# Gated cross-attention and FFN block: second FFN product spread over the next group's attention

## What was changed

The two stages become one. The 16 sequences form four teams of four. A team goes through its attention steps (five: the first makes only scores, the last only finishes), then through the first FFN product of its 512 tokens ("up", 16 chunks). Its second FFN product ("down") is cut into 32 units of four matmuls, which are placed between the pieces of the next team's attention steps: 9, 5, 5, 5 and 8 of them in the five steps. The last team's 32 units stand at the end. The transposes of q and k and the scores of the next team's first sequence are placed inside the up phase.

Scores become 16 products of a 32-row tile of q against the 32 rows of keys of one group, 128 columns each; each key group has its own PSUM bank, and k_diag is gone. The score banks also take the transposed probabilities, so the scores of one sequence wait for the copies of the one before. probs, q_t, k_t and qk_normed have one buffer where they had two.

W1 is split once (ScalarE the rounded half, VectorE the remainder). W0 no longer fits: its pairs of chunks are loaded and split on VectorE again for each team, in a ring of two, so 32 times 1,024 columns where it was 8 times. The Gelu result of a whole team is kept in float16, and GpSimd unpacks it to float32r in 16 chunks of 512 columns a team, in place of ScalarE. x and the context go through rings, and each sequence is normalised and transposed for the FFN in its own step.

The core of the diff:

```diff
+def units_after(j):
+    return ((0, 0, 9), (1, 1, 3), (1, 1, 3), (1, 1, 3), (1, 1, 6))[j]
...
+        w0_raw = sb("w0_raw", [P, W0_RING, KC, 2 * P])
+        w0_hi = sb("w0_hi", [P, W0_RING, KC, 2 * P], FP32R)
+        w0_lo = sb("w0_lo", [P, W0_RING, KC, 2 * P], FP32R)
+        w_out = sb("w_out", [P, PER_GROUP, D])
+        x_ring = sb("x_ring", [P, X_RING, D])
+        ctx_ring = sb("ctx_ring", [P, CTX_RING, KV])
+        hidden16 = sb("hidden16", [P, FC, TOKENS], FP16)
+        hidden = sb("hidden", [P, HIDDEN_RING, CHUNK, P], FP32R)
...
+            def load_w0(p):
+                if p >= W0_RING:
+                    sp.wait_ge(w0_split, p - W0_RING + 1)
+                c = p % PAIRS
+                view = w0_t[:, c * 2 * P:(c + 1) * 2 * P].rearrange("(k p) c -> p k c", p=P)
+                sp.dma_start(w0_raw[:, p % W0_RING, :, :], view).then_inc(w0_landed[p % W0_RING], 16)
...
+            def unpack_hidden(team, chunks):
+                for c in chunks:
+                    t, part = c // CHUNKS, c % CHUNKS
+                    if t == 0:
+                        pool.wait_ge(hidden_rounded, FC * team + CHUNK * (part + 1))
+                    used = TILES * CHUNKS * team + c - HIDDEN_RING + 1
+                    if used > 0:
+                        pool.wait_ge(chunk_summed, used)
+                    nc.gpsimd.tensor_copy(hidden[:, c % HIDDEN_RING, :, :],
+                                          hidden16[:, CHUNK * part:CHUNK * (part + 1), t * P:(t + 1) * P])\
+                        .then_inc(hidden_ready, 1)
...
+            def split_w0(p):
+                u = p % W0_RING
+                dve.wait_ge(w0_landed[u], 16 * (p // W0_RING) + 16)
+                if p >= W0_RING:
+                    dve.wait_ge(hidden_summed, 2 * (p - W0_RING) + 2)
+                nc.vector.tensor_copy(w0_hi[:, u, :, :], w0_raw[:, u, :, :]).then_inc(w0_hi_done, 1)
+                dve.wait_ge(w0_hi_done, p + 1)
+                nc.vector.tensor_tensor(w0_lo[:, u, :, :], w0_raw[:, u, :, :], w0_hi[:, u, :, :].bitcast(FP32),
+                                        ALU.subtract).then_inc(w0_split, 1)
...
+                first, last = PAIRS * team + W0_RING, PAIRS * (team + 1)
+                if team + 1 < TEAMS:
+                    nxt = TILES * (team + 1)
+                    split_w0(first)
+                    normalise(nxt + 1)
+                    moments(nxt + 2)
+                    for p in range(first + 1, last):
+                        if team == 0:
+                            split_w1_lo(p - first - 1)
+                        split_w0(p)
+                    if team == 0:
+                        split_w1_lo(W1_PARTS - 3)
+                    mask_and_max(nxt, range(GROUPS))
+                    if team == 0:
+                        split_w1_lo(W1_PARTS - 2)
+                        split_w1_lo(W1_PARTS - 1)
+                    split_w0(last)
...
+            def scores(f):
+                pe.wait_ge(q_copied, f + 1)
+                pe.wait_ge(k_copied, f + 1)
+                if f:
+                    pe.wait_ge(probs_copied_dve, 2 * f)
+                    pe.wait_ge(probs_copied_act, 2 * f)
                 for n in range(PER_GROUP):
                     for g in range(GROUPS):
+                        rows = slice(g * HD, (g + 1) * HD)
+                        last = nc.tensor.matmul(ps_scores[g][:, n * P:(n + 1) * P], q_t[rows, n * P:(n + 1) * P],
+                                                k_t[rows, :], start=True, stop=True)
+                last.then_inc(scored, 1)
...
-                    nc.tensor.matmul(ps_scores[n][:, :], q_t[:, c.u, n * P:(n + 1) * P], k_diag[:, c.u, :],
-                                     start=True, stop=True).then_inc(scored, 1)
...
+            def up(team, f):
+                if f == 0:
+                    pe.wait_ge(x2_copied, TILES * (team + 1))
+                if f % 2 == 0:
+                    pe.wait_ge(w0_split, PAIRS * team + f // 2 + 1)
+                if f >= 2:
+                    pe.wait_ge(hidden_rounded, FC * team + f - 1)
+                elif team:
+                    pe.wait_ge(tile_rounded, TILES * (team - 1) + 3 + f)
+                u, c = f // 2 % W0_RING, f % 2
+                for k in range(KC):
+                    for half in (w0_hi, w0_lo):
+                        last = nc.tensor.matmul(ps_ffn[f % 2][:, :], half[:, u, k, c * P:(c + 1) * P], x_t[:, k, :],
+                                                start=(k == 0 and half is w0_hi),
+                                                stop=(k == KC - 1 and half is w0_lo))
+                last.then_inc(hidden_summed, 1)
...
+            def down(team, unit):
+                t, pair = unit // UNITS, unit % UNITS
+                c = TILES * t + pair // 2
+                if pair == 0:
+                    if t < 2:
+                        pe.wait_ge(hidden_rounded, FC * team + FC - 1 + t)
+                    else:
+                        pe.wait_ge(tile_rounded, TILES * team + t - 1)
+                if pair % 2 == 0:
+                    pe.wait_ge(hidden_ready, TILES * CHUNKS * team + c + 1)
+                if team == 0 and t == 0:
+                    pe.wait_ge(w1_split, pair + 1)
+                for f in (2 * pair, 2 * pair + 1):
+                    for half in (w1_hi, w1_lo):
+                        last = nc.tensor.matmul(ps_ffn[t % 2][:, :], hidden[:, c % HIDDEN_RING, f % CHUNK, :],
+                                                half[:, f * D:(f + 1) * D], start=(f == 0 and half is w1_hi),
+                                                stop=(f == FC - 1 and half is w1_lo))
+                if pair % 2:
+                    last.then_inc(chunk_summed, 1)
...
+            def step(team, j, unit):
+                f, b = front_of(team, j), back_of(team, j)
+                def fill(unit, n):
+                    for _ in range(n if team else 0):
+                        down(team - 1, unit)
+                        unit += 1
+                    return unit
+                if f is not None and not early(f):
+                    transpose_qk(f)
+                if b is not None:
+                    transpose_probs(b)
+                    transpose_inv_sum(b, f)
+                unit = fill(unit, units_after(j)[0])
+                if f is not None and not early(f):
+                    scores(f)
+                if b is not None:
+                    apply_values(b, f)
+                unit = fill(unit, units_after(j)[1])
+                if b is not None:
+                    project(b)
+                if j >= 2:
+                    transpose_x2(b - 1)
+                unit = fill(unit, units_after(j)[2])
+                if j == TILES:
+                    transpose_x2(b)
...
+            for team in range(TEAMS):
+                unit = 0
+                for j in range(TILES + 1):
+                    unit = step(team, j, unit)
                 for f in range(FC):
+                    up(team, f)
+                    if team + 1 < TEAMS and f == EARLY_TRANSPOSE:
+                        transpose_qk(TILES * (team + 1))
+                    if team + 1 < TEAMS and f == EARLY_SCORES:
+                        scores(TILES * (team + 1))
+            for unit in range(TILES * UNITS):
+                down(TEAMS - 1, unit)
...
-            products(0)
-            with pe.Fori(1, FFN_GROUPS - 1) as group:
-                products(group)
-            last_products(FFN_GROUPS - 1)
```

More of the change, by code:

```diff
@@ L50 @@
 MASKED = -1e30
-W0_PART = 1024
-W0_PARTS = KC * F // W0_PART
+WARM_UP = 5
+X_RING = 8
+CTX_RING = 4
+PAIRS = FC // 2
+W0_RING = 2
+CHUNK = 4
+CHUNKS = FC // CHUNK
+HIDDEN_RING = 4
+UNITS = FC // 2
 W1_PART = 2
-WARM_UP = 5
 W1_PARTS = FC // W1_PART
+EARLY_TRANSPOSE, EARLY_SCORES = 11, 13
 FP32 = mybir.dt.float32
@@ L74, in sb @@
             return stack.enter_context(nc.sbuf_tensor(name, shape, dt))
[L77 to L86, removed]
+        with nc.sbuf_tensor("w1_raw", [P, FC * D], FP32) as w1_raw:
+            pass
@@ L88, in build @@
+        x_t = sb("x_t", [P, KC, TOKENS], FP32R)
+        x_normed = sb("x_normed", [P, 2, D], FP16)
+        ffn16 = sb("ffn16", [P, 2, D], FP16)
         bias0 = sb("bias0", [P, FC])
         bias1 = sb("bias1", [P, D])
[L90 to L197, removed]
@@ L200, in column @@
[L200 to L214, removed]
@@ L289, in attention, with x_tile, ctx_tile, halves_of @@
         x2_summed = sem("x2_summed")
-        class At:
-            def __init__(self, b, half, u):
-                self.b, self.half, self.u = b, half, u
-        def at(b):
-            return At(b, b // 2, b % 2) if 0 <= b < SEQS else None
-        def seq(tensor, b):
-            return tensor[:, b, :] if isinstance(b, int) else tensor[:, bass.ds(b, 1), :].rearrange("p a c -> p (a c)")
-        def steps(eng, step):
-            for b in range(2):
-                step(lambda k: at(b + k))
-            with eng.Fori(1, SEQS // 2 - 1) as i:
```

(228 more changed lines are left out.)

680 lines of the change are left out of this document (225 added, 455 removed).

## What the kernel has to compute

```python
def _L0_xattn_ref(q, k, v, q_norm_w, k_norm_w, w_out):
    q = _rms_norm(q, q_norm_w)
    k = _rms_norm(k, k_norm_w)
...
    q = q * cos + _rotate_half(q) * sin
    k = k * cos + _rotate_half(k) * sin
    qg = q.reshape(B, N_KV_HEADS, g, T, hd)
    scores = jnp.einsum('bgnqd,bgkd->bgnqk', qg, k) * scale
    scores = jnp.where(causal, scores, jnp.asarray(-1e+30, scores.dtype))
    attn = jax.nn.softmax(scores, axis=-1)
    out = jnp.einsum('bgnqk,bgkd->bgnqd', attn, v)
    out = out.reshape(B, N_HEADS, T, hd).transpose(0, 2, 1, 3).reshape(B, T, C)
    return out @ w_out.T

def _L0_ffn_ref(x, W0, bias0, W1, bias1):
    X = x.reshape(-1, H).astype(jnp.float16)
    D = jnp.dot(X.astype(jnp.float32), W0.T) + bias0
    D = jax.nn.gelu(D, approximate=False).astype(jnp.float16)
    E = jnp.dot(D.astype(jnp.float32), W1.T) + bias1
    return E.astype(jnp.float16).reshape(B, L, H)

x = x + jnp.tanh(g_xattn[0]) * _L0_xattn_ref(_layernorm(x, axis=-1), ctx_512, ctx_512, ...)
x = x + jnp.tanh(g_ffn[0]) * _L0_ffn_ref(_layernorm(x, axis=-1), ...)
```

## The kernel as it stood

| | before |
|---|---|
| median time, us | 440.12 |
| profiled execution: span, us | 437.4 |
| TensorE busy, us (share of the span) | 423.8 (97%) |
| VectorE busy | 217.2 (50%) |
| ScalarE busy | 241.0 (55%) |
| GpSimd busy | 114.3 (26%) |
| chain that ended last: first FFN product, second FFN product | 27%, 27% |

### Profiler output for the unedited kernel

How to read it: one execution, slowest core, us unless ns; L and a number is a source line. 1 busy time by engine, 2 the same in 40 slices (tenths; PEclk the granted TensorE clock), 3 DMA queues, 4 the chain that set the end, 5 groups by cost and what they waited for, 6 DMA issues and landing times.

```text
span 437.4 us, 7028 instructions
## 1 busy us (share of the span) xinstructions
PE 423.8 (97%) x1882; PEld 292.6 (67%) x1882; DVE 217.2 (50%) x946; ACT 241.0 (55%) x770; POOL 114.3 (26%) x126
## 2 busy tenths in 40 slices
PE   5799999999999999999999999999999999999995
PEld 2345555555555555567888888888888888888884
DVE  5698898989898989968700060000520001400004
ACT  1588888888888888844333343333433333433332
POOL 5566656666666666202000000000000000000002
PEclk9699999999999999999999999999999999999999
DMA  6673010101010101404400020000020000200002
GB/s 195 208 200 82 1 48 0 48 0 48 0 48 0 48 0 50 144 1 145 144 1 0 1 96 0 1 0 1 3 93 0 0 0 0 96 1 0 1 0 96
DMA packets 11553, 19.72 MB, mean 45 GB/s; under 512 B 1808, under 2 KB 3984, under 8 KB 11408
## 3 DMA queue, kind: packets, MB, share of 16 engines
q1 hardware_dynamic: 10816, 19.41, 13.8%
q10 hardware_dynamic: 720, 0.10, 0.1%
HBM read 15.31 MB, written 4.19 MB: 45 GB/s over the span
## 4 chain that ended last, share of the span: by engine, by line
PE 54%; DVE 1%; issue 0%
PE bank L911 27%; PE bank L171 27%; PE bank L146 1%; DVE x_all L861 0%; DVE ffn L856 0%
## 5 line engine op out<-in xcount | busy, mean ns | idle before, releaser
L821 ACT ACTIVATE hidden<-bank,bias 128x512 f16<-128x512 f32 x64 | 44.0, 687 | 143.9 <-PE bank L171 139.7
L446 ACT ACTIVATE probs<-probs,minus_max 128x128 f32<-128x128 f32 x256 | 98.9, 389 | 13.8 <-DVE minus_max L531 13.7
L171 PE MATMUL bank<-x_t,w_hi 128*128 128x512 f32 x256 | 100.7, 393 | 0.3 <-PEq L212 0.3
L911 PE MATMUL bank<-w_hi,hidden 128*128 128x512 f32 x256 | 100.5, 393 | 0.0
L171 PE MATMUL bank<-x_t,w_lo 128*128 128x512 f32 x256 | 100.4, 392 | 0.0
L911 PE MATMUL bank<-w_lo,hidden 128*128 128x512 f32 x256 | 99.8, 390 | 0.0
L155 DVE CAST x_t<-bank 128x1024 fp32r<-128x1024 f16 x4 | 4.9, 1223 | 130.5 <-PE bank L171 130.5
L667 PE MATMUL bank<-k_diag,q_t 128*128 128x512 f32 x128 | 65.9, 641 | 2.3 <-DVE k_diag L560 2.3
L813 POOL TENSOR_TENSOR x_all<-ffn_gated,x_all 128x512 f32<-128x512 f32 x2 | 3.0, 1518 | 225.9 <-ACT ffn_gated L841 225.9
L531 DVE CUSTOM_DVE_ANT_0 probs<-bank,causal 128x128 f32<-128x128 f32 x256 | 57.9, 286 | 4.4 <-issue 3.6
L710 PE MATMUL bank<-w_out,mixed_t 128*128 128x512 f32 x128 | 57.5, 592 | 0.0
(11 more groups left out here) (73 smaller groups left out, 442.1 us busy)
## 6 DMA issues: line engine op xcount, KB each, us to landing
w_raw<-in_w_t SPq DMA_DIRECT2D x16, 512.0 KB, 3.7
x_all<-in_x SPq DMA_DIRECT2D x16, 256.0 KB, 2.6
out<-x_all SPq DMA_DIRECT2D x16, 256.0 KB, 2.1
ctx_all<-in_ctx SPq DMA_DIRECT2D x16, 64.0 KB, 2.6
w_out<-in_w_out_t SPq DMA_DIRECT2D x1, 1024.0 KB, 8.6
norm_w<-in_q_norm_w SPq DMA_DIRECT2D x1, 256.0 KB, 3.3
bias<-in_bias SPq DMA_DIRECT2D x1, 256.0 KB, 4.9
norm_w<-in_k_norm_w ACTq DMA_DIRECT2D x1, 64.0 KB, 4.6
```

Source lines behind the costliest of these rows:

```text
L171: last = nc.tensor.matmul(ps_hidden[f % 2][:, :], half[:, k * F + f * P:k * F + (f + 1) * P], x_t[:, k, :], start=(k == 0 and half is w0_h ...
L446: nc.scalar.activation(row, row, ACT.Exp, bias=minus_max[:, c.u, h:h + 1], scale=-1.0, accum_out=prob_sum[:, c.u, h:h + 1]).then_inc(exped, 1)
L821: nc.scalar.activation(hidden16[:, f % 2, :], ps_hidden[f % 2][:, :], ACT.Gelu, bias=bias0[:, f:f + 1]).then_inc(hidden_rounded, 1)
L911: last = nc.tensor.matmul(ps_out[t][:, :], hidden[f % 3][:, t * P:(t + 1) * P], half[:, f * D:(f + 1) * D], start=(f == 0 and half is w1_h ...
```

## Expected

TensorE was taken to bound both stages. Terms 69 + 33 + 285 + 29 + 5 gave 421 us of span, about 424 us of time, range 408 to 446; faster 0.74, same 0.04, slower 0.22.

## Measured

Change in run time: +1.6%.

| | before | after |
|---|---|---|
| median time, us | 439.81 | 445.01 |
| profiled execution: span, us | 437.4 | 442.7 |
| TensorE busy, us | 423.8 | 396.4 |
| VectorE, ScalarE, GpSimd busy | 217.2, 241.0, 114.3 | 274.9, 211.0, 154.2 |

The kernel became slower: ratio 1.0157, 95% interval 1.0097 to 1.0216. TensorE has 27 us less to do and idles 46.3 us (442.7 - 396.4) where it idled 13.6.

What follows compares the result with a forecast made beforehand.

Steps and rivals of the forecast that it cites:

- first team's attention ends: First team's unfilled attention steps: TensorE starts at 12 us and attention ends near 69 us.
- first up phase: First team's first FFN product: 33 us instead of 29, because VectorE has W0 splits, W1 remainders, masks and one normalisation there.
- second to fourth team: Teams 2 to 4: each 33.6 us attention, 58.3 us FFN, about 3 us seams; 95 us each, 285 for three.
- last down phase and finish: End of the kernel: the last down phase takes 29 us and the finish 5.
- The scores: Attention scores: 16 row tiles write four banks, four run at once, so scores fall from 3.64 to about 1.1 us.
- The loop that was named: First team's steps: single-buffered scores, exponentials, transposes, copies and VectorE's other work form a loop of about 12 us.
- the remade W0 halves hide: Up phases after the first: remaking W0 halves hides, being 15 us of VectorE in a 29 us phase.
- The other side: Slower case: row tiles run one after another, scores stay 3.6 us, only the drained first team remains, 450 us; slower 0.22.

## Afterwards

### Why the prediction was wrong

The forecast was 424 us, faster; the kernel took 445.0, slower by 1.6%. The main cause of the measured outcome is attention that cannot keep TensorE busy alone, in the one team that has no units to fill it: the first team's attention takes 68 us of the span (12.5 to 80.6), of which TensorE is idle 23.6, half of all its idle time. The old schedule did without such a phase, since its steps of 10.92 us kept TensorE busy throughout. Second comes the data of the remade W0 halves, which is late in two teams and costs 4 us in each.

The forecast added up a span of 421 us; the profiled one was 442.7. By its terms, in us:

| term | forecast | measured | difference |
|---|---|---|---|
| first team's attention ends | 69 | 80.6 | +11.6 |
| first up phase | 33 | 35.8 | +2.8 |
| second to fourth team | 285 | 293.2 | +8.2 |
| last down phase and finish | 34 | 33.1 | -0.9 |

- The scores: right. Sixteen 32-row tiles, said to fall from 3.64 to about 1.1 us a sequence, took 1.1. With full rows in their place the new kernel took 490.2 us, 45 more. The Trainium skill, TensorEngine Tiling (Array Packing), section Tiling Modes, says that different tiles can load weights and multiply in parallel; the trace agrees, 1.17 against 3.81 us for 32 records.
- The first team: the step that failed. The prediction let its attention end near 69 us from a loop of about 12 us through scores, exponentials, transposes, copies and VectorE's other work. It ended at 80.6, for two reasons. First, a longer way than the one named set the step, at 13.07 us: scores, values, projection (3.7 us), then 6.1 us of VectorE's queue (residual, statistics, normalisation, moments of another sequence, copies), for which the next scores wait. The loop that was named does exist and was sized rightly: with only the moments moved out of that queue, steps took 11.8 us and the scores waited for the copies behind the exponentials and transposes. The up phase then began at 70.5 us and the kernel took 436.7 us. Second, the prediction priced idle slots at their length. They also cost clock: behind idle slots the granted clock was 0.75 from 67 to 80.4 us, and a projection took 5.96 us instead of 3.70. With the slots filled by useless matmuls the clock there was 1.00, the up phase began 4.4 us earlier, and the kernel took 439.0 us. Some 5 us of step length (four steps by 1.3) and 4.4 us of clock make up most of the 11.6.
- The last three teams, said to cost 95 us each: they cost 100.3, 100.2 and 92.7. The failed step is the sentence that the remade W0 halves hide because VectorE has room for them. It had room (17.7 us busy of 32), but its data came late: the third pair's load stood in the queue behind the last store of the team before and the loads of x, and VectorE waited 7.3 us for it, 3.9 of them because of that order. With those loads ahead of the stores the three teams took 96.4, 95.5 and 92.7 us and the kernel 439.1 (a ratio of 0.9946 to the kernel before, against 1.0157); without remaking at all the third team took 94.7 and the kernel 437.2. So 4 us in each of the second and third team were the order of a queue, not the price of the splits.
- The first up phase: 33 us forecast, 35.8 measured (80.56 to 116.36), with 4.4 us of waits for the halves and part of it at half clock.
- The other side was named for the wrong reason. It was said to need row tiles that run one after the other; the tiles did what was forecast, and the drained first team together with the late halves sufficed. That the stated range of 408 to 446 us holds 445.0 is luck, since nothing in its reasoning led there.

What the change bought is also clear. Row tiles alone in the old kernel gave 436.8 us, 0.8% faster, since VectorE and ScalarE, busy 9.9 and 9.4 us of a 10.92 us step, left it little more. The units between the steps are needed only because the new steps are long chains: with all units in one block the kernel took 503.3 us. The change freed TensorE of 27 busy us and gave back 33 as idle time.

Open: whether the repairs add up, which was not tried, and how much of the new step's 13.07 us comes from the score banks that also take the transposed probabilities, so that scores wait for copies, and how much from the normalisation for the FFN that each step now holds. No run gave the new kernel separate banks.

### What to carry to other kernels

When a bound engine is relieved, look at the next engine's share of the same step before counting the gain; here it was 9% away. Work that fills another stage's gaps has nothing to fill them in the first round, so price that round by its dependence chain, in the order of the queues that the chain passes, with the clock that idle slots will cost. For data remade each round, ask of each transfer what stands ahead of it in its queue, not only whether its consumer has time.

### What the runs showed of the hardware

Useless matmuls in idle slots made the kernel 6 us faster (445.0 to 439.0). The steps at full clock stayed as long as they were (13.2 us between scores, 39.34 to 52.55, against 13.07), while the first team's last projection took 3.62 us in place of 5.96, so it was the granted clock that gave it. In the 33 us before the clock fell (34 to 67) TensorE was busy 21.4 us and never idle for longer than 2.6 us at a time, so many short slots went before it and not a long one.

Four row tiles into four banks made 32 score records take 1.1 us, two into two banks (in the kernel before) made 16 take 1.1 us, while full rows take 3.7 us for 32. A record costs 0.117, 0.068 and 0.035 us with one, two and four tiles at once: in these three runs the gain follows the number of tiles. Tiles and banks were not varied apart.

VectorE and GpSimd slowed each other. VectorE's cast of 128x1024 took 0.69 us alone and 2.06 beside GpSimd's rotation, and GpSimd's sum 2.43 instead of 1.54 us, in the kernel after:

```profile
194.59 1.78 DVE L541 TENSOR_TENSOR w_lo<-w_raw,w_hi 128x1024 fp32r<-128x1024 f32 x1
195.37 2.43 POOL L305 TENSOR_TENSOR qk_roped<-qk_cos,qk_sin 128x640 f32<-128x640 f32 x1
196.29 2.06 DVE L539 CAST w_hi<-w_raw 128x1024 fp32r<-128x1024 f32 x1
```

The Trainium skill, SBUF — State Buffer, section Who interferes with whom, says that a VectorE copy or cast in a two-port mode and a GpSimd instruction block each other for a whole instruction. The cast agrees: it ended 0.55 us behind the sum (198.35 against 197.80), about the length of a cast alone, though no run shows its mode. The sum's own delay of 0.9 us was not the cast's doing: it is the time that the subtraction before it, a two-input instruction, still ran beside the sum (195.37 to 196.37). All this cost TensorE little here: with the loads moved ahead of the stores a cast still took 2.05 us, and TensorE was busy 31.18 of 32 us.
